# Gated linear attention with two layer norms: statistics moved from VectorE to ScalarE, the rest of the values from GpSimd to VectorE

**Profiler page.** How to read it: one execution, slowest core, us unless ns; L and a number is a source line. 1 busy time by engine, 2 the same in 40 slices (tenths; PEclk the granted TensorE clock), 3 DMA queues, 4 the chain that set the end, 5 groups by cost and what they waited for, 6 DMA issues and landing times.

```text
span 3137.9 us, 104485 instructions
## 1 busy us (share of the span) xinstructions
PE 2863.2 (91%) x39235; PEld 2081.7 (66%) x39235; DVE 2765.1 (88%) x8398; ACT 1719.9 (55%) x2871; POOL 1942.6 (62%) x2324
## 2 busy tenths in 40 slices
PE   5888888888888866599999999999999999999999
PEld 2334344433443335378888888888888888888888
DVE  4788989888998857699999999999999999999996
ACT  3333334333333313376777777776777677767774
POOL 4898999999999840255555555555555555555554
PEclk8899999998999987799999999999999999999999
DMA  4233332233232212000000000000000000000000
GB/s 153 84 98 97 104 93 92 89 97 101 93 105 89 84 50 87 18 16 21 23 23 18 21 23 23 18 20 23 23 23 17 22 23 23 18 21 23 23 15 16
DMA packets 118542, 157.29 MB, mean 50 GB/s; under 512 B 15168, under 2 KB 82656, under 8 KB 117568
## 3 DMA queue, kind: packets, MB, share of 16 engines
q1 hardware_dynamic: 118208, 152.10, 15.6%
HBM read 105.92 MB, written 33.55 MB: 44 GB/s over the span
## 4 chain that ended last, share of the span: by engine, by line
PE 56%; DVE 2%; issue 1%; ACT 0%; DVEq 0%; POOL 0%; POOLq 0%
PE ps_h L1698 7%; PE ps_a L1712 7%; PE ps_o L1723 7%; PE ps_o L1725 7%; PE ps_o L1724 7%; PE ps_h L1700 7%; PE ps_h L1699 7%; PE ps_s L1677 5%; PE ps_s L1674 1%; DVE i L1778 0%; DVE stage L1849 0%; DVE uh L1836 0%; DVEq L1840 0%; PE ps_s L1686 0%; DVE vl L1839 0%
## 5 line engine op out<-in xcount | busy, mean ns | idle before, releaser
L1502 POOL TENSOR_TENSOR gp<-stage,gp 128x512 f16<-128x512 f32 x512 | 593.4, 1159 | 861.8 <-DVE uh L1836 496.1
L1698 PE MATMUL ps_h<-ext,down_t 128*128 128x128 f16 x4096 | 719.2, 220 | 10.7 <-ACT stage L1592 10.7
L1699 PE MATMUL ps_h<-ext,down_t 128*128 128x128 f16 x4096 | 717.7, 220 | 0.0
L1700 PE MATMUL ps_h<-ext,down_t 128*128 128x128 f16 x4096 | 717.6, 220 | 0.0
L404 POOL TENSOR_TENSOR prod<-state,q_s 128x512 f32<-128x512 f32 x512 | 643.3, 1268 | 92.0 <-DVE state L708 91.3
L873 PE MATMUL o_ps<-prod,red 128*128 128x512 f32 x1024 | 567.6, 639 | 107.3 <-DVE og L638 105.4
L1592 ACT ACTIVATE stage<-ps_h,scl 128x512 f32<-128x512 f32 x512 | 350.1, 684 | 457.3 <-PE ps_h L1700 450.9
L1723 PE MATMUL ps_o<-up_s,gp 128*128 128x256 f16 x2048 | 558.3, 273 | 7.4 <-POOL gp L1502 3.9
L1725 PE MATMUL ps_o<-up_s,gp 128*128 128x256 f16 x2048 | 558.4, 273 | 0.0
L1724 PE MATMUL ps_o<-up_s,gp 128*128 128x256 f16 x2048 | 558.3, 273 | 0.0
L708 DVE TENSOR_TENSOR_SCAN state<-fb,carry,kv 128x512 f32<-128x512 f32 x320 | 402.2, 1271 | 48.4 <-POOL prod L404 38.0
(11 more groups left out here) (225 smaller groups left out, 5400.7 us busy)
## 6 DMA issues: line engine op xcount, KB each, us to landing
v_d<-v_dram SPq DMA_DIRECT2D x192, 256.0 KB
v_s<-v_p SPq DMA_DIRECT2D x192, 64.0 KB, 2.0
x_in<-in_L_attn_x SPq DMA_DIRECT2D x16, 512.0 KB, 3.8
v_dram<-v_f SPq DMA_DIRECT2D x16, 512.0 KB, 3.0
x_res<-in_L_attn_x SPq DMA_DIRECT2D x16, 512.0 KB, 5.9
x2t_dram<-x2t SPq DMA_DIRECT2D x16, 512.0 KB, 3.4
x_dram<-x SPq DMA_DIRECT2D x16, 512.0 KB, 4.2
exs<-x2t_dram SPq DMA_DIRECT2D x64, 128.0 KB, 2.1
```

The source lines that it names most:

```text
L1502: nc.gpsimd.tensor_tensor(gp[i][:, 1, :, ts], gh[i][:, j], gp[i][:, 0, :, ts], ALU.subtract).then_inc(s_gl, 1)
L1698: nc.tensor.matmul(out_k, down_t[:, 0, c, l, :], xt[i][:, 0, c, :], start=c == 0, stop=False)
L1699: nc.tensor.matmul(out_k, down_t[:, 0, c, l, :], xt[i][:, 1, c, :], start=False, stop=False)
L1700: last = nc.tensor.matmul(out_k, down_t[:, 1, c, l, :], xt[i][:, 0, c, :], start=False, stop=c == EG - 1)
```

**Timings so far.**

| | us |
|---|---|
| median of 3 runs | 3138.71 (3137.57 to 3141.53) |
| the profiled execution | 3139.71, span in the profile 3137.9 |
| attention, 16 steps | about the first 1,120 us of the span |
| TensorE, weight loads, VectorE, ScalarE, GpSimd, share of the span busy | 91%, 66%, 88%, 55%, 62% |
| the stretch 668 to 736 us (68 us): TensorE, VectorE, ScalarE, GpSimd busy | 59.50, 60.35, 25.11, 61.61 |
| granted TensorE clock in that stretch | 0.92 of full speed |

**Computes.**

```python
# x: (2, 4096, 256) f32, 16 heads of 16
def _layernorm(x, axis=-1, eps=1e-05):
    m = jnp.mean(x, axis=axis, keepdims=True)
    v = jnp.var(x, axis=axis, keepdims=True)
    return (x - m) / jnp.sqrt(v + eps)
def _L0_attn_ref(x, Wq, Wk, Wv, Wo, Wf1, Wf2, Wg1, Wg2, norm_weight):
    q = silu(x @ Wq); k = silu(x @ Wk); v = x @ Wv; f = sigmoid(x @ Wf1 @ Wf2)   # as heads
    def step(S, qkvf):
        S = ft[..., :, None] * S + kt[..., :, None] * vt[..., None, :]
        ot = jnp.einsum('bhk,bhkv->bhv', qt, S)
    ...
    g = jax.nn.sigmoid(x @ Wg1 @ Wg2)
    og = (o * g)                                      # as heads
    og = og * jax.lax.rsqrt(jnp.mean(og * og, axis=-1, keepdims=True) + EPS)
    return (og * norm_weight) @ Wo
x = x + _L0_attn_ref(_layernorm(x), ...)
x = x + _L0_ffn_ref(_layernorm(x), ...)               # product-key experts
```

**Modification.** Both layer norms' statistics go from VectorE's `bn_stats` and `bn_aggr` to ScalarE, as sums by `accum_out`: a pass for the sum, a small one that scales it, a pass for the squares around the mean, and one that adds epsilon. GpSimd keeps only the power. ScalarE multiplies by the reciprocal deviation to get the bias. The rest of the values is made by VectorE from PSUM, and TensorE waits for it before it writes that bank again. The narrow product (step 4 of the head) on TensorE moves from units 12 and 17 to 13 and 15, its evacuation on ScalarE behind the second value part; some steps of the tail move by one unit. The order on ScalarE changes as the diff shows.

```diff
-                nc.gpsimd.tensor_tensor(veps[:], mv[:, :, 1], eps4[:], ALU.add)
-                pool.drain()
-                nc.gpsimd.tensor_tensor(rstd[:], veps[:], mhalf[:], ALU.pow)
-                pool.drain()
-                nc.gpsimd.tensor_tensor(mr[:], mv[:, :, 0], rstd[:], ALU.mult)
-                pool.drain()
-                nc.gpsimd.tensor_tensor(nmr[:], zero[:], mr[:], ALU.subtract).then_inc(s_rstd, 1)
+                nc.gpsimd.tensor_tensor(rstd[:], veps[:], mhalf[:], ALU.pow).then_inc(s_rstd, 1)
...
-            def rest(n, g):
-
-
-                pool.wait_ge(s_ppfree, n * PP_STEPS + 3 + g)
-                nc.gpsimd.tensor_tensor(v_r[:, g, :], v_f[:, g, :], v_p[:, 0, g, :], ALU.subtract).then_inc(s_vr, 1)
...
                     if head and u == 0:
                         head_rstd(n + 1)
-                    if head and u in (13, 14):
-                        rest(n + 1, u - 13)
                     if head and u in (18, 19):
                         third_part(n + 1, u - 18)
-                    if tail and u == 21:
+                    if tail and u == 20:
...
+            def head_stats(n):
+                if not none_before(n):
+
+                    act.wait_ge(s_ppfull, (n - 1) * PP_STEPS + 2)
+                    act.wait_ge(s_nmr, n)
+                act.wait_ge(s_xin, n * 16 + 16)
+                for s in range(SUB):
+                    i = nc.scalar.activation(xn[:, s, :], x_in[:, s, :], ACT.Copy, scale=-1.0 / E, accum_out=less[:, s:s + 1])
+                i.then_inc(s_less, 1)
+                act.wait_ge(s_less, n + 1)
+                nc.scalar.activation(shift[:], less[:], ACT.Copy, scale=E ** -0.5).then_inc(s_shift, 1)
+                act.wait_ge(s_shift, n + 1)
+                for s in range(SUB):
+                    i = nc.scalar.activation(xn[:, s, :], x_in[:, s, :], ACT.Square, bias=shift[:, s:s + 1], scale=E ** -0.5,
+                                             accum_out=var[:, s:s + 1])
+                i.then_inc(s_sum, 1)
+                act.wait_ge(s_sum, n + 1)
+                nc.scalar.activation(veps[:], var[:], ACT.Identity, bias=eps[:, 0:1]).then_inc(s_var, 1)
+
+            def tail_stats(n):
+                if not none_before(n):
+
+                    act.wait_ge(s_cov, n)
+                    act.wait_ge(s_nmr2, n)
+                act.wait_ge(s_x1, n + 1)
+                for s in range(SUB):
+                    i = nc.scalar.activation(x2[:, s, 0:E], x1[:, s, :], ACT.Copy, scale=-1.0 / E, accum_out=less2[:, s:s + 1])
+                i.then_inc(s_less2, 1)
+                act.wait_ge(s_less2, n + 1)
+                nc.scalar.activation(shift2[:], less2[:], ACT.Copy, scale=E ** -0.5).then_inc(s_shift2, 1)
+                act.wait_ge(s_shift2, n + 1)
+                for s in range(SUB):
+                    i = nc.scalar.activation(x2[:, s, 0:E], x1[:, s, :], ACT.Square, bias=shift2[:, s:s + 1], scale=E ** -0.5,
+                                             accum_out=var2[:, s:s + 1])
+                i.then_inc(s_sum2, 1)
+                act.wait_ge(s_sum2, n + 1)
+                nc.scalar.activation(veps2[:], var2[:], ACT.Identity, bias=eps[:, 0:1]).then_inc(s_var2, 1)
+
             def head_norm(n):
                 act.wait_ge(s_rstd, n + 1)
-                if not none_before(n):
-
-                    act.wait_ge(s_ppfull, (n - 1) * PP_STEPS + 2)
+                for s in range(SUB):
+                    i = nc.scalar.activation(nmr[:, s:s + 1], less[:, s:s + 1], ACT.Copy, scale=rstd[:, s:s + 1])
+                i.then_inc(s_nmr, 1)
+                act.wait_ge(s_nmr, n + 1)
                 for s in range(SUB):
                     i = nc.scalar.activation(xn[:, s, :], x_in[:, s, :], ACT.Identity, bias=nmr[:, s:s + 1],
                                              scale=rstd[:, s:s + 1])
@@ -446,9 +467,10 @@
 
             def tail_norm(n):
                 act.wait_ge(s_rstd2, n + 1)
-                if not none_before(n):
-
-                    act.wait_ge(s_cov, n)
+                for s in range(SUB):
...
+            def thin(n, b):
                 evac(n, b, 4, low[:], ACT.Copy, w_scl[0:48, 5:6])
...
-            def during(n, b, tail, head):
+            def during(n, b, tail, head, ahead):
 
                 if head:
                     head_norm(n + 1)
@@ -529,31 +553,41 @@
                     tail_rms(n - 1)
                 if head:
                     values(n + 1, 1 - b)
+                if ahead:
+                    head_stats(n + 2)
+                if head:
                     second_part(n + 1)
+                    thin(n + 1, 1 - b)
                 forget(n, b, 1)
+                if tail:
+                    tail_stats(n - 1)
                 if head:
                     query(n + 1, 1 - b, 0)
                     query(n + 1, 1 - b, 1)
-                if tail:
-                    tail_norm(n - 1)
                 tail_sq(n, 0)
                 if head:
                     keys(n + 1, 1 - b, 0)
                 if tail:
+                    tail_norm(n - 1)
+                if head:
+                    keys(n + 1, 1 - b, 1)
+                if tail:
                     tail_x2t(n - 1)
                 if head:
-                    keys(n + 1, 1 - b, 1)
                     gates(n + 1, 1 - b)
                     forget(n + 1, 1 - b, 0)
...
+            def head_rest(n, b, g):
+
+                dve.wait_ge(s_ppfree, n * PP_STEPS + 3 + g)
+                nc.vector.scalar_tensor_tensor(v_r[:, g, :], pp[(b * PP_STEPS + 2 + g) % 2][:], w_scl[:, 4:5], v_p[:, 0, g, :],
+                                               ALU.mult, ALU.subtract).then_inc(s_vr, 1)
...
-            def heavy(n, b, tail, head, cov, stats):
+            def heavy(n, b, tail, head, cov):
 
                 dve.wait_ge(s_ppfree, n * PP_STEPS + 11)
                 kv_mult(n, b, 0)
@@ -724,43 +742,35 @@
                     scan(n, b, u)
                     if u % 4 == 0 and u:
                         save_carry(n, b, u // 4 - 1)
-                    if head and u == 0:
-                        head_var(n + 1)
                     if tail and u == 4:
                         tail_gate(n - 1, 1 - b, 1)
                     if cov and u == 4:
                         tail_cacc(n - 2)
                     if head and u in (5, 6):
                         head_low(n + 1, 1 - b, u - 5)
+                    if head and u in (11, 13):
+                        head_rest(n + 1, 1 - b, (u - 11) // 2)
                     if tail and u in (9, 10):
                         tail_ogn(n - 1, u - 9)
-                    if tail and u in (17, 18):
-                        tail_x1(n - 1, u - 17)
-                    if tail and u in (19, 20):
-                        tail_stats(n - 1, u - 19)
-                    if tail and u == 21:
-                        tail_var(n - 1)
+                    if tail and u in (16, 17):
+                        tail_x1(n - 1, u - 16)
                     if u == 20:
                         tail_gate(n, b, 0)
-                    if stats and u in (29, 31):
-                        head_stats(n + 2, (u - 29) // 2)
-                    if tail and u in (27, 28):
-                        tail_low(n - 1, u - 27)
+                    if tail and u in (28, 29):
+                        tail_low(n - 1, u - 28)
...
                 elif step < 9:
+                    if step in (4, 5) and 0 in halves:
+
+                        pe.wait_ge(s_vr, n * EG + step - 3)
                     if step == 2 and 0 in halves:
...
-                        if u in (25, 26):
-                            tail_x2t(n - 1, u - 25)
+                        if u in (26, 27):
+                            tail_x2t(n - 1, u - 26)
                     if head_next:
                         if u in (4, 5):
                             head(n + 1, 1 - b, u - 4)
                         if 8 <= u < 12:
                             head(n + 1, 1 - b, 2 + (u - 8) // 2, ((u - 8) % 2,))
-                        if u in (12, 17):
-                            head(n + 1, 1 - b, 4, ((u - 12) // 5,))
+                        if u in (13, 15):
+                            head(n + 1, 1 - b, 4, ((u - 13) // 2,))
```

More of the change, by code:

```diff
@@ L116, in attention @@
         mhalf = sb("mhalf", [P, SUB])
-        eps4 = sb("eps4", [P, SUB])
         x_in = sb("x_in", [P, SUB, E])
         x_res = sb("x_res", [P, SUB, E])
-        st = sb("st", [P, SUB, 6])
-        mv = sb("mv", [P, SUB, 2])
+        less = sb("less", [P, SUB])
+        shift = sb("lshift", [P, SUB])
+        var = sb("lvar", [P, SUB])
         veps = sb("veps", [P, SUB])
         rstd = sb("rstd", [P, SUB])
-        mr = sb("mr", [P, SUB])
         nmr = sb("nmr", [P, SUB])
-        zero = sb("zero", [P, SUB])
         xn = sb("xn", [P, SUB, E])
@@ L145, in attention @@
         x1 = sb("x1", [P, SUB, E])
-        st2 = sb("st2", [P, SUB, 6])
-        mv2 = sb("mv2", [P, SUB, 2])
+        less2 = sb("less2", [P, SUB])
```

(55 more changed lines are left out.)

**After the run.** Change in run time: -1.2%.

The changed kernel takes 3100.07 us (median of 4 runs, 3096.33 to 3103.74) against 3138.14 us of the kernel before on the same chip. The ratio is 0.9875, with a 95% interval of 0.9862 to 0.9889: 38 us faster, where 86 us were forecast.

The account below looks back on a forecast made before the run. No engine bound alone: VectorE, GpSimd and TensorE, each busy about nine tenths of a step, wait for each other. Terms -3.2, +1.4, -3.0, -1.6 and +1.0 gave -5.4 us a step, 86 us over 16: 3053 us, range 3025 to 3105.

Parts of the forecast that it names:

- The stop of 3.16 us at unit 16: VectorE's first standstill in each attention step, waiting for GpSimd's products; to vanish with the rests gone from GpSimd, -3.2 us.
- The work on VectorE: Attention step: statistics leave VectorE, four pairs of 0.75 us, -3.0 us; two passes for the rests come, +1.4 us.
- Half of the wait for spread values given back: VectorE's second stop in each step, 3.17 us behind TensorE's wait for the gated output; half saved, -1.6 us.
- 1.0 us for new waits: Attention step: tail's statistics ahead of the queries' evacuation, and the rest of the values gating a TensorE step; +1.0 us.
- ScalarE's new work: 16 more passes over 256 columns a step, 8.3 us and some small operations; room from an 11.57 us wait.
- the evacuation of the queries: Slower path: ScalarE does it after the tail's statistics, TensorE waits, clock falls; +2.6 us a step; slower 0.09.
- 16 equal steps: Attention loop: 16 steps of 68.2 us, about 1,090 us; -5.4 us in each, 86 us together.
- Nothing in the expert stage: The expert stage behind the attention steps was taken as untouched by the change.

**Why the prediction was right in direction and gave over twice the gain.**

A step is 512 tokens, worked off in 32 units, one value row each. The rests are the values less their first bf16 part, and the narrow product is the projection with 48 columns.

The main cause of the measured 38 us is that in each attention step VectorE lost a 3.2 us stop at the scan of unit 16 and 1.3 us of work, and kept 3.2 us of these 4.5 as gain (68.2 to 65.0 us a step). Most of the rest went into waits for TensorE, some into waits for products that GpSimd makes. Most of the gain comes with the statistics and the earlier narrow product, which no run separates: with the rests put back on GpSimd the kernel was still 25 us faster than before.

**The stop of 3.16 us at unit 16, forecast to vanish with the two rests on GpSimd: it vanished, for another reason.** The row named GpSimd's products as releaser, and I took it as read. The product that this scan needs by the kernel's semaphores, the one of unit 8, had long been done. The scan also needs the forget gate's second half, which ScalarE copies into PSUM. In the kernel before, ScalarE's order put it behind the narrow product, which TensorE finished only at unit 17, and behind the second part of the values, which waits for GpSimd's rests. The timeline of the kernel before has it:

```profile
627.92 1.15 POOL L378 TENSOR_TENSOR v_r<-v_f,v_p 128x512 f32<-128x512 f32 x1
628.04 0.68 ACT L434 ACTIVATE low<-pp,w_scl 48x512 f32<-48x512 f32 x1 [9.93 <-PE pp L812]
628.62 1.14 ACT L479 ACTIVATE v_p<-v_r 128x512 bf16<-128x512 f32 x2
629.03 1.27 POOL L404 TENSOR_TENSOR prod<-state,q_s 128x512 f32<-128x512 f32 x1
629.66 0.58 ACT L497 ACTIVATE fb<-f_s 128x512 f32<-128x512 f32 x1
```

`fb` ended at 630.24 us and the scan began at 630.36. Each of the two alone keeps the stop: with the rests moved to VectorE but the narrow product left at unit 17 it was 3.2 us and the kernel 76 us slower; with the narrow product at unit 15 and the statistics on ScalarE but the rests on GpSimd it was 2.7 us. With only ScalarE's order changed, so that `fb` comes first, the stop was gone and the kernel 13 us faster (ratio 0.9937 to 0.9991), its runs spread over 31 us. With 14 matmuls a step left out of the kernel before and nothing else changed, the stop was still there and its row named `fb` (39.5 us, 12 times). The change removed both conditions at once.

**The work on VectorE, forecast at -3.0 + 1.4 = -1.6 us a step: near, with some luck.** Over the 14 whole steps its busy time went from 841.3 to 822.5 us, 60.1 to 58.8 us a step, -1.3. The sum left out the eight aggregations of the statistics, another 0.8 us a step by their rows (8.8 us in 11.7 steps), which left too; with them the forecast would have been -2.4.

**Half of the wait for spread values given back, -1.6 us a step: the step that failed.** The wait went from 38.4 us in 11.7 steps to 49.8 and 6.4 (its lines for `g_s` and for issue) in 12.3: 3.3 to 4.6 us, so +1.3 instead of -1.6. The one long stop behind TensorE's wait for the gate shrank from 3.17 to 0.88 us, as forecast. But in place of one stop a step there are now five or six short ones. What the forecast had wrong is that VectorE, once faster, would find TensorE ready. With the statistics off VectorE and the rests left on GpSimd, this wait rose to 5.3 us a step, though TensorE had neither of the two new waits named next. With only the stop at unit 16 taken away it stayed at 3.4 us, in 34 pieces over 12 steps instead of 12.

TensorE also got two new waits of its own, where the forecast had 1.0 us for all new waits: 1.4 us a step for the rest, because VectorE now reads the PSUM bank, and 1.3 us for the second layer norm, whose output ScalarE hands over later. With these two taken out of the changed kernel, VectorE's wait for spread values fell from 4.6 to 3.0 us a step, and the ratio to the kernel before from 0.9875 to 0.9833, about 13 us. But the mean step stayed at 64.9 us against 65.0: VectorE's wait for the attention output rose from 0.7 to 1.4 us a step, and the rests, then read from SBUF, took 1.10 us each instead of 0.73. So the two waits feed the short stops, and that they cost the missing gain is not shown.

**1.0 us for new waits: roughly right in kind, wrong in place.** ScalarE's new work took 9.8 us a step (busy 343.2 us over the 14 whole steps before, 480.4 after). No wait for the evacuation of the queries appears; the second layer norm was late instead, by up to 1.7 us. Not in the forecast was VectorE's wait for the products that GpSimd makes, 7.0 us in 12.3 steps, 0.6 us a step.

**16 equal steps: wrong at the end.** The 14 steps with a following one brought 45.2 us. The stretch from there to the last step's second norm took 151.3 us in both, where 10.8 us less were forecast: no later step's head stands there. What sets the time of this stretch was not tried.

**Nothing in the expert stage: off by 5.7 us in the profiled executions, most of it beside a lower clock.** Here the granted clock at the start of that stage was 0.65 in the changed kernel (1230 to 1250 us) against 0.93 before (1273 to 1289 us), with the same instructions. The first is the changed kernel, the second the kernel before; six matmuls take 2.76 us at 1.2 GHz and 1.46 at 2.4 GHz:

```profile
1232.91 2.76 PE L1688 MATMUL ps_s<-m_w,exs 128*128 128x512 f16 x6
```

```profile
1276.14 1.46 PE L1677 MATMUL ps_s<-m_w,exs 128*128 128x512 f16 x6
```

In the changed kernel all four such groups ran at the lower level, before only the first: from the start of the first to the end of the fourth there are 14.5 us against 10.0. Why the clock rose later is open.

The sum, for the profiled executions: 86.4 forecast, less 30.4 in the first 14 steps (75.6 against 45.2), 10.8 in the last two and 5.7 behind them, and 0.3 more ahead of the first, gives the measured 39.9. Of the 30.4, 7.6 us are two steps of the changed kernel in which the clock fell (70.8 and 66.4 us instead of 64.8).

What stays open: what holds the changed kernel's step at 64.8 us. 14 fewer matmuls a step, 3.0 us by estimate, shortened one step by 0.8 us, but TensorE's busy time there fell by 1.3 us only, at a granted clock of 0.97 instead of 1.00, and the mean step did not shorten (65.5 us against 65.0). So TensorE as the limit is not ruled out. Nor was VectorE's 59 us of work with the loop through the gate at units 20 to 22 tried by itself.

**What to carry to other kernels.**

When a wait has several conditions, find for each of them when it was met, and look last at what the row names: here the engine named was innocent, and the forget gate stood two places too deep in ScalarE's queue. Between engines in fixed order, a stop or work that is removed on one comes back in part as waits for the others, here 1.3 of 4.5 us a step for TensorE, so do not also book a smaller wait as gain. Count the waits that the new reader of a buffer brings to the queue of its next writer: with the rests moved alone, one unit ahead of the product that writes the bank next, TensorE waited 3.2 us a step for them and the kernel was 76 us slower.

**What the runs showed of the hardware.**

- Less TensorE work lowered its granted clock. Without 14 of the projections' matmuls a step it went from 0.93 to 0.87 over 200 to 1000 us in the kernel before, which became 11 us slower, and from 0.98 to 0.95 in the changed kernel. In the kernel before, TensorE's busy time hardly fell with it, from 832.9 to 829.3 us in 14 steps.
- In the kernel before, the matmuls behind the 6.31 us wait ran at half clock: 1.48 us for three of 512 columns at 643.06 us and 0.81 us at 648.30 us, once the clock was back. The Trainium skill, "TensorE: Matmul & The Clock Gate", section "HAM oscillation — how this bites in real kernels", tells of such waits that let the clock fall; this trace agrees. After the 2.42 us wait of the changed kernel the clock stayed up.
- In one step of the changed kernel the clock fell to 0.50 (624 to 632 us) with no long wait ahead of it: TensorE was busy for all of 618 to 624 us, and its longest wait in that step was 2.4 us. That step took 70.8 us instead of 64.8. What brought it down no run here shows. The row is of the changed kernel:

```profile
618.00:624.00 6.00, 6.00 (x14) 2.01 (x12) 5.33 (x8) 4.14 (x6) 6.00 (x6) 0.88 0.34 95
624.00:632.00 8.00, 8.00 (x9) 2.15 (x9) 4.65 (x6) 1.69 (x3) 6.88 (x6) 0.50 0.59 191
```

- A sum taken along with a ScalarE pass is an instruction of its own, but nearly hidden: a copy of 256 columns took 0.40 us and the read of its sum 0.19 us, and the pair recurred every 0.40 us. The statistics of one norm took 4.4 us (326.98 to 331.35 us):

```profile
327.38 0.41 ACT L426 ACTIVATE xn<-x_in 128x256 f32<-128x256 f32 x1
327.69 0.19 ACT L426 ACTIVATION_READ_ACCUMULATOR xn<-x_in 128x1 f32 x1
327.78 0.40 ACT L426 ACTIVATE xn<-x_in 128x256 f32<-128x256 f32 x1
```
